# A tensor-product message layer: another order of the products on TensorE, and one-hots made on ScalarE

### What does this kernel compute?

```python
def _L1_gnn_ref(node_hiddens, edge_attr, edge_sh, w1_s, ..., edge_index):
    h = jax.nn.silu(edge_attr @ fc_w1 * (1.0 / np.sqrt(float(NUM_BASIS))))   # NUM_BASIS = 8
    h = jax.nn.silu(h @ fc_w2 * (1.0 / np.sqrt(64.0)))
    w = h @ fc_w3 * (1.0 / np.sqrt(64.0))
    wA, wB, wC, wD = jnp.split(w, 4, axis=1)                                 # 64 columns each
    ...                                                                      # ys, yv: projected node rows
    src = edge_index[0]
    dst = edge_index[1]
    es = ys[dst]
    ev = yv[dst]
    sh0 = edge_sh[:, :1]
    sh1 = edge_sh[:, 1:]
    m0a = wA * es * sh0
    m0b = wD * jnp.einsum('eud,ed->eu', ev, sh1) * INV_SQRT3
    m1a = wB[:, :, None] * es[:, :, None] * sh1[:, None, :]
    m1b = wC[:, :, None] * ev * sh0[:, :, None]
    mid_s = jnp.concatenate([m0a, m0b], axis=1)
    mid_v = jnp.concatenate([m1a, m1b], axis=1)
    ns = jax.ops.segment_sum(mid_s, src, num_segments=N)
    nv = jax.ops.segment_sum(mid_v, src, num_segments=N)
    ...                                                                      # degree, output products, norms

x = _layernorm(x + _L0_gnn_ref(...), axis=-1)
x = _layernorm(x + _L1_gnn_ref(x, edge_attr_8, edge_attr_4, ..., edge_index), axis=-1)
x = _layernorm(x + _L2_gnn_ref(...), axis=-1)
x = _layernorm(x + _L3_gnn_ref(...), axis=-1)
```

### Which lines change?

On TensorE the records of macro m+3 are turned in the middle of the turn, where those of macro m+2 were turned at its start. `layer_1` now opens the turn, and `layer_3` comes ahead of the last chunk's sum, where it came behind it. On ScalarE the eviction of turned records is taken one macro ahead, before the copies of `layer_3`'s result. The one-hots leave VectorE: ScalarE takes the absolute distance between node number and key for each chunk, and one more operation makes max(0, 1 - distance) of all four.

```diff
--- before.py
+++ after.py
@@ -1796,7 +1796,7 @@
             project("p1", 2, qz, loads, groups, evac, store_rows(y1, D), prepare=split)
 
 
-            s = stages("e1", "oh", "tr", "at", "h1", "g1", "h2", "g2", "w", "wac", "wr", "msg", "sum", "flush")
+            s = stages("e1", "far", "oh", "tr", "at", "h1", "g1", "h2", "g2", "w", "wac", "wr", "msg", "sum", "flush")
             s_rec = [sem(f"e1_rec{u}") for u in range(U)]
             gathered = gathers(U, NM + 3)
             every_gather = list(rounds_gathered)
@@ -1808,6 +1808,7 @@
             at = work[0:Q * WS, 0:P]
             h1 = work[:, 128:384]
             h2 = work[:, 384:640]
+            away = work[:, 640:1152].rearrange("p (q n) -> p q n", q=Q)
             wac = work[:, 1536:2048].rearrange("p (q a n) -> p q a n", q=Q, a=2)
             wb = work[:, 2048:2304].rearrange("p (q n) -> p q n", q=Q)
             spare = gat[:, 1, 2:4, :].rearrange("p a b -> p (a b)")
@@ -1895,44 +1896,60 @@
                 for m in range(2):
                     for part in (transposes, layer_1, layer_2, layer_3):
                         part(e, Macro(0, m))
+                transposes(e, Macro(0, 2))
 
                 def turn(e, M):
 
-                    transposes(e, M(2))
+                    layer_1(e, M(2))
                     sums(e, M(0), 0)
-                    layer_1(e, M(2))
+                    layer_2(e, M(2))
                     sums(e, M(0), 1)
-                    layer_2(e, M(2))
+                    transposes(e, M(3))
                     sums(e, M(0), 2)
+                    layer_3(e, M(2))
                     sums(e, M(0), 3)
-                    layer_3(e, M(2))
                 macro_loops(0, None, turn)(e)
 
-            def act(e, m):
+            def distances(e, m, some):
+                if some[0] == 0:
+                    e.wait_ge(s_rec[m.u], m.turns(16))
+                    e.wait_ge(s["oh"], m.done(1))
+                for q in some:
+                    last = A.activation(away[:, q, :], iota[:, :], ACT.Abs, scale=-1.0, bias=r_sb[:, m.u, q, 1:2])
+                if some[-1] == Q - 1:
+                    last.then_inc(s["far"], 1)
+
+            def one_hots(e, m):
+                e.wait_ge(s["far"], m.done())
+                e.wait_ge(s["sum"], m.done(U))
+                A.activation(oh[:, m.u, :, :], away, ACT.Relu, scale=-1.0, bias=1.0).then_inc(s["oh"], 1)
+
+            def turned(e, m):
                 e.wait_ge(s["tr"], m.done())
                 e.wait_ge(s["h1"], m.done(1))
                 A.activation(at, ps[0:Q * WS, 0, 0:P], ACT.Copy).then_inc(s["at"], 1)
+
+            def act(e, m, then, nxt=None):
                 e.wait_ge(s["h1"], m.done())
                 e.wait_ge(s["h2"], m.done(1))
                 A.activation(h1, ps[:, 1, 0:2 * P], ACT.Silu, scale=8.0 ** -0.5).then_inc(s["g1"], 1)
+                if nxt:
+                    distances(e, nxt, range(0, 2))
                 e.wait_ge(s["h2"], m.done())
                 e.wait_ge(s["w"], m.done(1))
                 A.activation(h2, ps[:, 0, 0:2 * P], ACT.Silu, scale=MUL ** -0.5).then_inc(s["g2"], 1)
+                if nxt:
+                    distances(e, nxt, range(2, Q))
+                turned(e, then)
                 e.wait_ge(s["w"], m.done())
                 e.wait_ge(s["wr"], m.done(1))
                 for q in range(Q):
                     last = A.activation(wac[:, q], psW[:, q, 0:3:2, :], ACT.Copy, scale=r_sb[:, m.u, q, 2:3])
                 last.then_inc(s["wac"], 1)
-
-            def one_hot(e, m, q):
-                if q == 0:
-                    e.wait_ge(s_rec[m.u], m.turns(16))
-                    e.wait_ge(s["sum"], m.done(U))
-                ins = V.tensor_scalar(oh[:, m.u, q, :], iota[:, :], r_sb[:, m.u, q, 1:2], None, ALU.is_equal)
-                if q == Q - 1:
-                    ins.then_inc(s["oh"], 1)
-
-            def messages(c, e, m, nxt):
+                if nxt:
+                    one_hots(e, nxt)
+
+            def messages(c, e, m):
 
                 y = rows_y[m.u]
                 yv = y[:, :, MUL:4 * MUL].rearrange("p q (d n) -> p q d n", d=3)
@@ -1941,14 +1958,10 @@
                 o = msg[m.v]
                 e.wait_ge(s_gather[m.u], m.turns(64) + gathered[m.u])
                 k = c(V.tensor_tensor(g3, yv, shb, ALU.mult))
-                one_hot(e, nxt, 0)
-                one_hot(e, nxt, 1)
                 c.wait(k)
                 k = c(V.tensor_tensor(dot, g3[:, :, 0, :], g3[:, :, 1, :], ALU.add))
-                one_hot(e, nxt, 2)
                 c.wait(k)
                 k_dot = c(V.tensor_tensor(dot, dot, g3[:, :, 2, :], ALU.add))
-                one_hot(e, nxt, 3)
                 e.wait_ge(s["sum"], m.done(2))
                 e.wait_ge(s["wac"], m.done())
                 k_wb = c(V.tensor_tensor(wb, psW[:, :, 1, :], y[:, :, 0:MUL], ALU.mult))
@@ -1975,11 +1988,8 @@
                 c(V.memset(rows[:, 0:384], 0.0))
                 c.wait()
                 e.sem_inc(S("e1_go"), 1)
-                for m in range(2):
-                    for q in range(Q):
-                        one_hot(e, Macro(0, m), q)
                 cc = Chain(e, cB)
-                messages(cc, e, Macro(0, 0), Macro(0, 2))
+                messages(cc, e, Macro(0, 0))
                 per = cc.n
                 e.wait_ge(S("zeroed"), 1)
 
@@ -1987,7 +1997,7 @@
                     c = Chain(e, cB)
                     c.n = per * M(1).off
                     c.enter(M(1).i, U * per)
-                    messages(c, e, M(1), M(3))
+                    messages(c, e, M(1))
                     assert c.n - c.at == per
                     add_sums(c, e, M(0))
                 macro_loops(0, None, turn)(e)
@@ -1997,8 +2007,16 @@
                 macro_loops(3, pool_a, lambda e, M: pool_a(e, M(3)))(e)
                 all_landed(e, every_gather)
 
-            phase(sync=sync, gpsimd=pool,
-                  scalar=macro_loops(2, act, lambda e, M: act(e, M(2))), tensor=tensor, vector=dve)
+            def scalar(e):
+                for m in range(2):
+                    distances(e, Macro(0, m), range(Q))
+                    one_hots(e, Macro(0, m))
+                turned(e, Macro(0, 0))
+                for m in range(2):
+                    act(e, Macro(0, m), Macro(0, m + 1))
+                macro_loops(0, None, lambda e, M: act(e, M(2), M(3), M(2)))(e)
+
+            phase(sync=sync, gpsimd=pool, scalar=scalar, tensor=tensor, vector=dve)
 
 
             w2 = wts[:, 0:P].rearrange("p (k n) -> p k n", k=2)
```

### Where does the old version spend its time?

How to read it: one execution, slowest core, us unless ns; L and a number is a source line. 1 busy time by engine, 2 the same in 40 slices (tenths; PEclk the granted TensorE clock), 3 DMA queues, 4 the chain that set the end, 5 groups by cost and what they waited for, 6 DMA issues and landing times. The chain is left out here.

```text
span 8333.5 us, 124299 instructions
## 1 busy us (share of the span) xinstructions
PE 5786.7 (69%) x26560; PEld 3629.7 (44%) x26561; DVE 5935.7 (71%) x16480; ACT 2464.8 (30%) x7477; POOL 5883.0 (71%) x5564
## 2 busy tenths in 40 slices
PE   5100046666666665899999968999999997555554
PEld 2000034444444444444444445666666664334433
DVE  7000069999999997788888878999999997222224
ACT  0000034444444443233333323444444442000000
POOL 4777777777777775688888845666666665777773
PEclk8555567777777777999999979999999998777776
DMA  2000034444444443233223334444444444333344
GB/s 89 20 1 1 1 96 112 116 114 116 116 113 116 114 115 72 78 84 84 85 84 85 84 45 119 125 125 126 126 126 125 125 126 99 104 104 104 104 101 52
DMA packets 405872, 777.60 MB, mean 93 GB/s; under 512 B 195938, under 2 KB 225356, under 8 KB 405196
## 3 DMA queue, kind: packets, MB, share of 16 engines
q0 software_dynamic: 279488, 712.60, 33.1%
q1 hardware_dynamic: 126348, 64.59, 2.7%
HBM read 736.75 MB, written 40.07 MB: 93 GB/s over the span
## 5 line engine op out<-in xcount | busy, mean ns | idle before, releaser
L1845 POOL DMA_INDIRECT gat<-y,rec_sb_s x892 | 1194.8, 1339 | 274.5 <-issue 267.1
L1397 POOL DMA_INDIRECT gat<-kv,rec_sb_s x900 | 862.7, 959 | 398.5 <-issue 314.0
L2114 POOL DMA_INDIRECT gat<-x,rec_sb_d x892 | 848.8, 952 | 313.4 <-issue 263.6
L968 POOL DMA_INDIRECT gat<-kv,rec_sb_d x896 | 862.8, 963 | 278.7 <-issue 242.7
L1593 DVE TENSOR_REDUCE small<-ps 128x2 f32<-128x1024 f32 x884 | 1040.5, 1216 | 0.5 <-PE ps L1461 0.3
L2129 PE MATMUL ps<-gat,oh 128*128 128x256 f32 x1760 | 646.8, 533 | 513.0 <-DMA gat<-x,rec_sb_d 389.1
L434 POOL DMA_INDIRECT rec_d<-small x784 | 770.1, 982 | 322.8 <-issue 246.6
L495 POOL DMA_INDIRECT rec_s<-wts,rows x784 | 775.6, 989 | 255.3 <-issue 245.5
L1886 PE MATMUL ps<-big,oh 128*128 128x512 f32 x1760 | 943.2, 635 | 0.0
L990 PE MATMUL ps<-work,oh 128*128 128x128 bf16 x896 | 90.6, 225 | 1150.0 <-DVE oh L1156 1149.3
L1001 PE MATMUL ps<-qz,work 128*128 x1792 | 749.4, 591 | 144.2 <-issue 143.4
(11 more groups left out here) (279 smaller groups left out, 13426.6 us busy)
## 6 DMA issues: line engine op xcount, KB each, us to landing
gat<-kv,rec_sb_s POOLq DMA_INDIRECT x900
gat<-kv,rec_sb_d POOLq DMA_INDIRECT x896
rec_sb_s<-rec_s SPq DMA_DIRECT2D x448, 32.0 KB, 2.3
gat<-y,rec_sb_s POOLq DMA_INDIRECT x892
gat<-x,rec_sb_d POOLq DMA_INDIRECT x892
rec_d<-small POOLq DMA_INDIRECT x784
rec_s<-wts,rows POOLq DMA_INDIRECT x784
rec_s<-gat SPq DMA_DIRECT2D x4, 1808.0 KB, 17.6
```

Of the source, the lines that this page charges most:

```text
L968: e.indirect_dma_start(out=gat[:, m.u, q, :], out_offset=None, in_=table, in_offset=bass.IndirectOffsetOnAxis(ap=r_sb[:, m.u, q, 0:1].bitc ...
L1397: e.indirect_dma_start(out=gat[:, m.u, q, :], out_offset=None, in_=table, in_offset=bass.IndirectOffsetOnAxis(ap=r_sb[:, m.u, q, 0:1].bitc ...
L1845: e.indirect_dma_start(out=rows_y[m.u][:, q, :], out_offset=None, in_=y1, in_offset=bass.IndirectOffsetOnAxis(ap=r_sb[:, m.u, q, 0:1].bitc ...
L2114: e.indirect_dma_start(out=gat[:, m.u, q, 0:D], out_offset=None, in_=x3, in_offset=bass.IndirectOffsetOnAxis(ap=r_sb[:, m.u, q, 0:1].bitca ...
```

### What were the times without the change?

| | |
|---|---|
| time, median of 3 | 8337.51 us (8336.04 to 8338.58) |
| the profiled execution | 8335.27 us, span 8333.5 us |
| busy share of the span | PE 69%, PE weight loads 44%, DVE 71%, ACT 30%, POOL 71% |
| this layer's loop, 3900 to 4100 us: busy of 200 us | PE 194.4, PE weight loads 94.8, DVE 178.2, ACT 62.8, POOL 162.8 |
| the same stretch: granted TensorE clock | 1.00 |

### Faster or slower?

The edit cost 1.0% of the run time.

| | before | after |
|---|---|---|
| median | 8336.91 us (6 runs) | 8423.63 us (6 runs) |
| lowest to highest | 8333.19 to 8339.24 us | 8422.05 to 8425.84 us |
| ratio | | 1.0104, 95% interval 1.0091 to 1.0117 |

The kernel became slower by 86.7 us. Over the whole loop of this layer, from the start of the first macro's degree sum to that of the last, the traces show 4864.19 - 3416.77 = 1,447.4 us before and 4963.55 - 3426.28 = 1,537.3 us after. That is 89.9 us more, 0.41 us for each of the 219 steps, and so it accounts for the whole difference to within the few us by which single runs of one kernel differ.

The account below looks back on a forecast made before the run. The prediction took a TensorE-VectorE loop to bound the changed kernel: 5.00 - 0.50 + 1.07 + 1.34 = 6.91 us, 6.96 with handoff, 0.35 above 6.61. Over 220 macros, about 77 us more: 8413 us, range 8340 to 8445.

Parts of the forecast that it names:

- What set the pace before: In the kernel before, TensorE sets the pace at 6.61 us a macro; VectorE waits 0.74 to 0.80 us each turn.
- The hold: TensorE's wait at the first product for the turned records' eviction: 0.18 us, perhaps 0.35 by starts; removal worth 40 to 77 us.
- The loop: TensorE and VectorE wait for each other once the third product precedes the last chunk's sum: 6.96 us a macro.
- third product: TensorE, from the start of layer_3's product to the next operation: 1.07 us, newly inside the loop.
- last sum: From the last chunk's sum on TensorE to VectorE's degree sum: 1.34 us of the loop.
- The handoff: Passing from the end of VectorE's message product to the start of the third product: some 0.05 us.
- The one-hots' half value: One-hots leaving VectorE shorten the loop by about 0.5 of their 1.07 us, having partly filled gaps before two dot-product additions.
- VectorE's part: VectorE from degree sum to the end of the product giving wr: 5.00 us, less 0.50 for the one-hots.
- strongest way to the other side: One-hots give back all 1.07 us, loop about 6.4 us, some 46 us faster, 8291 us; 0.19 chance of over 0.2% faster.
- its new operations would fall where it waited: ScalarE, busy 62.8 us of 200, gains work, but only in stretches where it waited.

### Why was the prediction right?

**What set the pace before.** The prediction said TensorE, with a short hold for the eviction of the turned records. The hold was 0.18 us a time, and after the change TensorE waits for turned records no more. With the records turned early and no other wait in the way (the changed kernel with the buffer given free earlier) a macro took 6.33 us against 6.61, 0.28 us less, between the 0.18 and the 0.35 us named for the hold; that run also has the one-hots on ScalarE, so that it doesn't give the early turning a price of its own.

**The loop, the main cause.** The prediction said that putting the third product ahead of the last chunk's sum makes TensorE and VectorE wait for each other: last sum, accumulation, next messages up to the semaphore that frees the third product's buffer, third product, last sum. This is the cause of the 86.7 us. In the changed kernel TensorE stood idle 0.63 us ahead of the third product in each macro until VectorE's message product was done, and the macro grew from 6.61 to 7.03 us. With the third product's move alone, made in the kernel before, the time was 8539.4 us. With all of the change kept and only the buffer's semaphore given 1.20 us of VectorE's work earlier, it was 8277.3 us, below the 8335.3 us of the kernel before. The move alone is enough for a loss, and with the loop opened none is left, though ScalarE still does all of its added work.

**The terms.** The forecast loop was 6.96 us and the measured one 7.03 us: VectorE 4.47 us for 4.50, third product 1.07 for 1.07, last sum 1.35 for 1.34. The handoff, from the end of VectorE's product to the start of the third product, was put at 0.05 us with no row behind it and took 0.14 us; with 0.14 the forecast would have been 7.05 us a macro and, by 220 x 0.09 = 20 us more, 8433 us instead of 8413. It is the one term of the loop that was clearly mis-sized. The measured 8423.6 us lies between: VectorE's part was 0.03 us shorter than forecast and so took back a third of the handoff's error, and the few us left are no more than single runs of one kernel differ by (8333.2 to 8339.2 us for the kernel before).

**The one-hots' half value.** The prediction took 0.50 us of their 1.07 us off the loop, since they had filled gaps in a chain of dependent operations. VectorE's part fell from 5.00 us to 4.47 us, by 0.53 us. The size was right, and the reason given for it covers only half of the difference. These are VectorE's rows in the kernel before:

```profile
4006.29 0.47 DVE L1931 TENSOR_SCALAR oh<-iota,rec_sb_s 128x128 f32<-128x128 f32 x2
...
4006.69 0.41 DVE L1947 TENSOR_TENSOR gat<-gat 128x256 f32<-128x256 f32 x1
...
4007.02 0.28 DVE L1931 TENSOR_SCALAR oh<-iota,rec_sb_s 128x128 f32<-128x128 f32 x1
4007.22 0.42 DVE L1950 TENSOR_TENSOR gat<-gat 128x256 f32<-128x256 f32 x1
```

Neighbouring operations overlap, so that two one-hots took 6.69 - 6.29 = 0.40 us from start to start and one took 7.22 - 7.02 = 0.20 us: 0.80 us for the four, not the 1.07 us of their busy time. Of these 0.80 us some 0.24 came back as gaps. The two dot-product additions now start 0.98 and 0.46 us after the operations that they wait for, where the operation next in the queue used to start 0.87 and 0.33 us after them. The prediction's strongest way to the other side, in which all 1.07 us came off and the program became faster by 46 us, did not come true.

**ScalarE.** The prediction said its new operations would fall where it waited. That held in the changed kernel, though with little room: its one-hot operation ended 0.06 us before the silu behind it started (4001.69 + 0.64 = 4002.33 and 4002.39), and it hung on the third product's new place. With the third product put back last, everything else kept, the time was 8394.6 us: the one-hot operation then stood between the copies and the first silu, and the second product waited 0.61 us a macro. With that one operation moved ahead of the copies it was 8286.7 us. The prediction did not name this second loop. It was not needed for its number, but it explains why undoing the suspected part alone gives back only 29 of the 87 us.

### What carries over to other kernels?

Before a product is moved ahead of another on TensorE, list what it waits for and what the work now behind it releases; if both ends lie on the same other engine, add up the loop, for it may be longer than either engine's own work. Where such a loop binds, look at which operation gives a buffer free: here a semaphore tied to the last read of the buffer, two operations earlier, was worth 146 us with the same work. Work taken off an engine is worth what it took from start to start, not its busy time, less the gaps that it had filled (here 0.53 us of 1.07). On the engine that receives it the place in the queue counts: with the third product back in its old place, moving one one-hot operation from ahead of a silu that TensorE waited for into a stretch in which the engine waited anyway was worth 108 us.

### What did the runs show of the hardware that was not expected?

GpSimd's gathers became shorter, though nothing in them changed: 1,339 ns on average in the kernel before, 1,105 ns after. These are the same gathers of node rows, from the pages before, after, and of the run with only the third product moved (busy, mean ns, idle before):

```profile
L1845 POOL DMA_INDIRECT gat<-y,rec_sb_s x892 | 1194.8, 1339 | 274.5 <-issue 267.1
```

```profile
L1846 POOL DMA_INDIRECT gat<-y,rec_sb_s x892 | 986.0, 1105 | 568.2 <-DMA rec_sb_s<-rec_s 344.0
```

```profile
L1845 POOL DMA_INDIRECT gat<-y,rec_sb_s x892 | 1294.4, 1451 | 377.2 <-issue 358.2
```

They are long in the two kernels that make the one-hots on VectorE and short in all four that make them on ScalarE (1,076 to 1,105 ns). Yet the one-hots do not lengthen a gather themselves. Timelines of the kernel before, then of the kernel after:

```profile
4008.74 0.95 DVE L1958 TENSOR_TENSOR big<-work,gat 128x768 f32<-128x768 f32 x1
4008.77 2.61 POOL L1845 DMA_INDIRECT gat<-y,rec_sb_s  x1 [0.30 <-issue]
...
4009.61 0.95 DVE L1961 TENSOR_TENSOR big<-work,rec_sb_s 128x768 f32<-128x768 f32 x1
```

```profile
4005.44 0.95 DVE L1971 TENSOR_TENSOR big<-work,gat 128x768 f32<-128x768 f32 x1
4005.98 1.23 POOL L1846 DMA_INDIRECT gat<-y,rec_sb_s  x1 [0.30 <-issue]
```

An undisturbed gather takes 0.95 us. The first one here ends at 4011.38, 0.82 us after the end of L1961; the second at 4007.21, 0.82 us after the end of L1971. In the six traces together 2,450 gathers of this loop took over 1.03 us, and 2,447 of them ended 0.79 to 0.85 us after the end of a VectorE `tensor_tensor` with both inputs in SBUF; not one ended so after a one-hot or after a `tensor_tensor` with an input in PSUM. The Trainium skill, in "SBUF — State Buffer", section "Who interferes with whom", says that a VectorE instruction with two SBUF inputs contends with a GpSimd instruction that reads SBUF; these rows agree. It also says that `tensor_scalar`, the operation of the one-hots, can hold the ports that VectorE and GpSimd share; no row here shows a gather held by one.

What differs between the kernels is how many such operations a gather sits out. Before, 163 of the 892 gathers took over 2.3 us, as the one above, which sat out two in a row; after, none took over 1.75 us, although VectorE makes the same message products. That this comes from where in them a gather starts is not shown: no run moves the gathers alone. Between 3900 and 4100 us no VectorE operation waited for a gather in either kernel. In the last eight macros of the kernel before, the three macros of lead were used up and VectorE waited 0.3 to 1.1 us for a gather in each; these turns took some 0.8 us longer in all, so that it explains nothing of the 86.7 us.
